# A fused attention and feed-forward kernel: the step orders of four engines are written anew

## The diff under test

Four strings that hold the orders of the steps are replaced; products, tiles, buffers and `FILL` are as before. The wait that is added to `f_r` is the one that `f_k` already has, since `f_r` may now come ahead of it. Cut to the stretches that differ most (PE is TensorE):

```diff
 TENSOR_ORDER
-pair:0.0 pair:0.1 pre_n2:0 pair:1.0 pair:1.1 pre_len:0 pre_v:0 pair:2.0 pair:2.1 pre_turn:2 pair:3.0 pair:3.1 pv:0.0
-pv:0.1 pair:4.0 pair:4.1 pre_proj:2 pair:5.0 pv:1.0 pv:1.1 pv:2.0 pair:5.1 pair:6.0 pv:2.1 pv:3.0 pv:3.1 pv:4.0 pair:6.1
+pair:0.0 pair:0.1 pre_n2:0 pair:1.0 store:0 pair:1.1 pre_turn:2 pre_v:0 pre_len:0 pair:2.0 pair:2.1 pre_proj:2 pair:3.0
+pair:3.1 pair:4.0 pv:0.0 pv:0.1 pair:4.1 pair:5.0 pv:1.0 pv:1.1 pv:2.0 pair:5.1 pv:2.1 pair:6.0 pv:3.0 pair:6.1 pv:3.1
...
-pair:9.0 pair:9.1 pre_n2:1 pair:10.0 evac:0 pair:10.1 evac:1 pre_v:1 comb:1 pair:11.0 pair:11.1 pv:8.0 pv:8.1 pv:9.0
+pv:13.1 evac:2 pair:15.0 pair:15.1 f_turn:F1.0 pre_v:1 pair:16.0 pv:14.0 pv:14.1 pv:15.0 pair:16.1 pair:17.0 f_k:F1.0
...
-comb:4 c_q:0 c_k:0 pair:22.0 pair:22.1 pv:20.0 pv:20.1 pv:21.0 pair:23.0 pv:21.1 pair:23.1 c_score:0.0 pair:24.0 pv:22.0
-pv:22.1 pair:24.1 f_turn:F1.1 pair:25.0 pv:23.0 pv:23.1 evac:5 pv:24.0 pair:25.1 pair:26.0 comb:5 c_v:0 c_score:0.1
-pair:26.1 pair:27.0 pv:24.1 pv:25.0 pv:25.1 evac:6 pv:26.0 pair:27.1 pair:28.0 c_pturn:0.0 f_k:F1.1 pv:26.1 pv:27.0
-pv:27.1 pair:28.1 pair:29.0 f_r:F1.1 f_turn:F1.2 f_v:F1.1 pair:29.1 comb:6 c_pturn:0.1 f_k:F1.2 c_pv:0.0 pair:30.0
-pair:30.1 f_r:F1.2 c_pv:0.1 f_v:F1.2 pair:31.0 pair:31.1 pv:28.0 pv:28.1 pv:29.0 pv:29.1 pv:30.0 pv:30.1 pv:31.0 pv:31.1
-c_turn:1 c_turn:2 comb:7 c_k:1 c_k:2 c_q:1 evac:7 c_v:1 c_q:2 c_score:1.2 c_v:2 c_score:1.3 f_turn:F1.3 f_turn:F2.0
+c_turn:0 comb:6 pair:30.0 pair:30.1 c_q:0 f_r:F1.2 f_v:F1.2 c_k:0 pair:31.0 pair:31.1 pv:28.0 pv:28.1 pv:29.0 pv:29.1
+pv:30.0 pv:30.1 pv:31.0 pv:31.1 evac:7 c_turn:1 c_score:0.0 c_score:0.1 comb:7 c_turn:2 c_k:1 c_q:1 c_pturn:0.0 c_v:0
+store:2 c_v:1 c_pturn:0.1 c_score:1.2 c_pv:0.0 c_k:2 c_q:2 f_turn:F1.3 c_pv:0.1 c_score:1.3 f_turn:F1.4 c_score:2.0
 VECTOR_ORDER
-pre_norm:2 pre_sel:1 pre_n2:0 pre_xn:2 pre_len:0 pre_sel:2 pre_v:0 pre_bits:0 pre_turn:2 evac:0 comb:0 comb_total:0
-pre_proj:2 comb_rec:0 evac:1 comb_ctx:0 pre_n2:1 pre_v:1 comb_add:0 comb:1 comb_total:1 comb_rec:1 comb_ctx:1 comb_add:1
+pre_sel:1 pre_sel:2 pre_xn:2 pre_n2:0 pre_turn:2 pre_v:0 pre_len:0 pre_bits:0 evac:0 pre_proj:2 comb:0 fold
+comb_total:0 evac:1 comb_rec:0 comb_ctx:0 comb_add:0 pre_n2:1 pre_len:1 comb:1 comb_total:1 comb_rec:1 comb_ctx:1
 SCALAR_ORDER
-pair:0.0 pair:0.1 pair:1.0 pair:1.1 pre_v:0 pair:2.0 pair:2.1 pair:3.0 pair:3.1 pair:4.0 pair:4.1 pair:5.0 pre_proj:2
+pre_sel:2 pair:0.0 pair:0.1 pair:1.0 pair:1.1 pre_v:0 pair:2.0 pair:2.1 pair:3.0 pair:3.1 pair:4.0 pre_proj:2 pair:4.1
 POOL_ORDER
-pre_norm:0 pre_norm:1 pre_xn:0 pre_turn:0 pre_xn:1 hash_weights v_bias:0 pre_norm:2 pads pre_bits:0 f_norm:F1.0
+pre_norm:0 pre_norm:1 pre_xn:0 pre_turn:0 pre_xn:1 hash_weights pre_norm:2 pads v_bias:0 pre_bits:0 f_norm:F1.0
 f_r:
                     if N.name not in u.fold:
                         pe.wait_ge(N.mixed, mixed(plan, N, u))
+                    else:
+                        pe.wait_ge(fold_ready, 1)
+                        pe.wait_ge(N.xT_ready, u.i + 1)
```

More of the change, by code:

```diff
@@ L109 @@
 pre_norm:0 pre_norm:1 pre_xn:0 pre_turn:0 pre_xn:1 pre_turn:1 pre_proj:0 pre_proj:1 pre_sel:0 pre_sel:1 pre_sel:2
-pair:0.0 pair:0.1 pre_n2:0 pair:1.0 pair:1.1 pre_len:0 pre_v:0 pair:2.0 pair:2.1 pre_turn:2 pair:3.0 pair:3.1 pv:0.0
-pv:0.1 pair:4.0 pair:4.1 pre_proj:2 pair:5.0 pv:1.0 pv:1.1 pv:2.0 pair:5.1 pair:6.0 pv:2.1 pv:3.0 pv:3.1 pv:4.0 pair:6.1
-pair:7.0 pv:4.1 pv:5.0 pv:5.1 store:0 pair:7.1 store:1 comb:0 pair:8.0 pv:6.0 pair:8.1 pv:6.1 pv:7.0 pv:7.1 store:2
-pair:9.0 pair:9.1 pre_n2:1 pair:10.0 evac:0 pair:10.1 evac:1 pre_v:1 comb:1 pair:11.0 pair:11.1 pv:8.0 pv:8.1 pv:9.0
@@ new lines @@
+pair:3.1 pair:4.0 pv:0.0 pv:0.1 pair:4.1 pair:5.0 pv:1.0 pv:1.1 pv:2.0 pair:5.1 pv:2.1 pair:6.0 pv:3.0 pair:6.1 pv:3.1
+pv:4.0 store:1 pair:7.0 pair:7.1 pv:4.1 pv:5.0 pair:8.0 comb:0 pair:8.1 pv:5.1 pv:6.0 pv:6.1 pair:9.0 pair:9.1 pv:7.0
+pv:7.1 evac:0 pv:8.0 pv:8.1 pair:10.0 pair:10.1 pre_n2:1 pair:11.0 pair:11.1 pv:9.0 pv:9.1 pair:12.0 evac:1 pre_len:1
+comb:1 pair:12.1 pv:10.0 pv:10.1 pair:13.0 pair:13.1 pv:11.0 pv:11.1 pair:14.0 pv:12.0 pv:12.1 pair:14.1 pv:13.0
+pv:13.1 evac:2 pair:15.0 pair:15.1 f_turn:F1.0 pre_v:1 pair:16.0 pv:14.0 pv:14.1 pv:15.0 pair:16.1 pair:17.0 f_k:F1.0
@@ new lines @@
+pair:17.1 pv:15.1 pv:16.0 pv:16.1 evac:3 pair:18.0 pair:18.1 pv:17.0 pv:17.1 pair:19.0 comb:2 comb:3 pair:19.1 f_v:F1.0
+pair:20.0 f_r:F1.0 pair:20.1 pair:21.0 pv:18.0 pv:18.1 pair:21.1 pv:19.0 pv:19.1 pair:22.0 pv:20.0 pair:22.1 pv:20.1
+pair:23.0 pv:21.0 pv:21.1 pair:23.1 pair:24.0 pv:22.0 pv:22.1 pair:24.1 f_turn:F1.1 comb:4 pair:25.0 evac:4 pv:23.0
+pv:23.1 pair:25.1 evac:5 pair:26.0 pv:24.0 pv:24.1 pair:26.1 comb:5 f_k:F1.1 f_r:F1.1 pair:27.0 pair:27.1 pv:25.0
+pv:25.1 pv:26.0 pv:26.1 pair:28.0 pair:28.1 pv:27.0 pv:27.1 f_v:F1.1 f_turn:F1.2 pair:29.0 evac:6 pair:29.1 f_k:F1.2
@@ new lines @@
+c_turn:0 comb:6 pair:30.0 pair:30.1 c_q:0 f_r:F1.2 f_v:F1.2 c_k:0 pair:31.0 pair:31.1 pv:28.0 pv:28.1 pv:29.0 pv:29.1
+pv:30.0 pv:30.1 pv:31.0 pv:31.1 evac:7 c_turn:1 c_score:0.0 c_score:0.1 comb:7 c_turn:2 c_k:1 c_q:1 c_pturn:0.0 c_v:0
+store:2 c_v:1 c_pturn:0.1 c_score:1.2 c_pv:0.0 c_k:2 c_q:2 f_turn:F1.3 c_pv:0.1 c_score:1.3 f_turn:F1.4 c_score:2.0
+f_k:F1.3 store:3 f_r:F1.3 store:4 f_k:F1.4 f_r:F1.4 f_v:F1.3 c_pturn:1.2 f_v:F1.4 c_pturn:1.3 c_score:2.1 c_pv:1.2
+c_pturn:2.0 c_pv:1.3 f_turn:F2.0 c_v:2 c_turn:3 c_turn:4 c_k:3 c_q:3 c_v:3 c_k:4 c_pv:2.0 c_pturn:2.1 c_q:4 c_score:3.2
@@ L128 @@
+f_k:F2.0 c_pv:2.1 c_v:4 c_score:4.3 f_turn:F2.1 c_pturn:3.2 f_v:F2.0 f_r:F2.0 c_pv:3.2 c_pturn:4.3 f_k:F2.1 f_r:F2.1
+f_turn:F2.2 c_pv:4.3 f_k:F2.2 f_r:F2.2 f_turn:F2.3 f_v:F2.1 f_turn:F2.4 f_v:F2.2 f_k:F2.3 f_k:F2.4 f_r:F2.3 f_v:F2.3
 f_r:F2.4 f_v:F2.4
@@ L131 @@
 VECTOR_ORDER = """
-pre_norm:0 pre_norm:1 pre_xn:0 pre_turn:0 pre_xn:1 hash_weights pre_turn:1 hash_sums pre_proj:0 pre_proj:1 pre_sel:0
-pre_norm:2 pre_sel:1 pre_n2:0 pre_xn:2 pre_len:0 pre_sel:2 pre_v:0 pre_bits:0 pre_turn:2 evac:0 comb:0 comb_total:0
-pre_proj:2 comb_rec:0 evac:1 comb_ctx:0 pre_n2:1 pre_v:1 comb_add:0 comb:1 comb_total:1 comb_rec:1 comb_ctx:1 comb_add:1
-f_norm:F1.0 f_aggr:F1.0 f_xn:F1.0 fold pre_len:1 pre_bits:1 f_sq:F1.0 evac:2 f_v:F1.0 comb:2 comb_total:2 f_add:F1.0
-comb_rec:2 c_norm:0 evac:3 comb_ctx:2 c_aggr:0 c_xn:0 comb_add:2 evac:4 comb:3 comb_total:3 comb_rec:3 comb_ctx:3
@@ L137 @@
[L137 to L146, removed]
@@ L147 @@
-f_norm:F2.4 f_aggr:F2.4 f_sq:F2.1 f_xn:F2.4 f_sq:F2.2 f_v:F2.1 f_add:F2.1 f_sq:F2.3 f_v:F2.2 f_add:F2.2 f_sq:F2.4
-f_v:F2.3 f_add:F2.3 f_v:F2.4 f_add:F2.4
+pre_norm:0 pre_norm:1 pre_xn:0 pre_turn:0 pre_xn:1 pre_turn:1 hash_weights hash_sums pre_proj:0 pre_proj:1 pre_sel:0 pre_norm:2
+pre_sel:1 pre_sel:2 pre_xn:2 pre_n2:0 pre_turn:2 pre_v:0 pre_len:0 pre_bits:0 evac:0 pre_proj:2 comb:0 fold
+comb_total:0 evac:1 comb_rec:0 comb_ctx:0 comb_add:0 pre_n2:1 pre_len:1 comb:1 comb_total:1 comb_rec:1 comb_ctx:1
@@ new lines @@
+comb_add:1 f_norm:F1.0 evac:2 f_aggr:F1.0 f_xn:F1.0 pre_v:1 pre_bits:1 f_sq:F1.0 evac:3 comb:2 comb_total:2 comb_rec:2
+comb_ctx:2 f_v:F1.0 f_add:F1.0 comb_add:2 comb:3 evac:4 comb_total:3 comb_rec:3 comb_ctx:3 c_norm:0 comb_add:3
+f_norm:F1.1 f_aggr:F1.1 f_xn:F1.1 comb:4 evac:5 comb_total:4 f_turn:F1.1 comb_rec:4 f_mix:F1.1 comb_ctx:4 comb_add:4
+comb:5 comb_total:5 comb_rec:5 comb_ctx:5 comb_add:5 f_sq:F1.1 f_norm:F1.2 c_aggr:0 f_aggr:F1.2 f_xn:F1.2
+c_xn:0 evac:6 f_v:F1.1 f_add:F1.1 c_norm:1 f_sq:F1.2 comb:6 c_aggr:1 c_xn:1 comb_total:6 c_k:0 comb_rec:6 f_v:F1.2
@@ new lines @@
+comb_ctx:6 f_add:F1.2 c_norm:2 comb_add:6 c_aggr:2 c_xn:2 evac:7 c_score:0.0 c_score:0.1 comb:7 comb_total:7 c_k:1
+comb_rec:7 comb_ctx:7 c_pturn:0.0 comb_add:7 f_norm:F1.3 c_pturn:0.1 f_aggr:F1.3 f_norm:F1.4 c_score:1.2 f_xn:F1.3
+c_pv:0.0 f_aggr:F1.4 c_k:2 f_turn:F1.3 f_xn:F1.4 f_mix:F1.3 c_score:1.3 c_pv:0.1 c_pturn:1.2 c_score:2.0 f_sq:F1.3
+f_norm:F2.0 f_sq:F1.4 f_v:F1.3 f_aggr:F2.0 f_v:F1.4 f_add:F1.3 c_norm:3 f_xn:F2.0 f_add:F1.4 c_aggr:3 c_norm:4
+c_pturn:1.3 c_aggr:4 c_pturn:2.0 c_score:2.1 c_xn:3 c_pv:1.2 c_xn:4 c_pturn:2.1 c_pv:1.3 f_turn:F2.0 f_norm:F2.1 c_k:3
@@ L149 @@
+c_k:4 f_aggr:F2.1 c_pv:2.0 f_mix:F2.0 c_score:3.2 c_pv:2.1 f_xn:F2.1 f_sq:F2.0 c_score:4.3 f_norm:F2.2 f_turn:F2.1
+f_aggr:F2.2 c_pturn:3.2 f_mix:F2.1 c_pv:3.2 f_xn:F2.2 f_v:F2.0 c_pturn:4.3 f_add:F2.0 f_norm:F2.3 f_sq:F2.1 c_pv:4.3
+f_aggr:F2.3 f_norm:F2.4 f_aggr:F2.4 f_xn:F2.3 f_sq:F2.2 f_xn:F2.4 f_v:F2.1 f_add:F2.1 f_v:F2.2 f_sq:F2.3 f_add:F2.2
+f_sq:F2.4 f_v:F2.3 f_add:F2.3 f_v:F2.4 f_add:F2.4
 """
 SCALAR_ORDER = """
-pre_norm:0 pre_norm:1 pre_xn:0 pre_turn:0 pre_xn:1 pre_proj:0 pre_proj:1 pre_sq:0 pre_sel:0 pre_sel:1 pre_sq:1 pre_sel:2
@@ L163 @@
-f_k:F2.2 f_r:F2.2 f_turn:F2.4 f_k:F2.3 f_k:F2.4 f_r:F2.3 f_r:F2.4
+pre_norm:0 pre_norm:1 pre_xn:0 pre_turn:0 pre_xn:1 pre_proj:0 pre_proj:1 pre_sq:0 pre_sel:0 pre_sel:1 pre_sq:1
+pre_sel:2 pair:0.0 pair:0.1 pair:1.0 pair:1.1 pre_v:0 pair:2.0 pair:2.1 pair:3.0 pair:3.1 pair:4.0 pre_proj:2 pair:4.1
```

(16 more changed lines are left out.)

## What the kernel has to compute

```
x = hidden_states                        # (16, 512, 128), float32
x = x + hash_attention(layernorm(x))     # 16 heads of 8; softmax(q q^T / sqrt(8) + mask) v,
                                         # mask: 0 where the hash bits of query and key agree, else -10000
x = x + ffn(layernorm(x))                # F1: sigmoid(xr W_r) * (relu(xk W_k)^2 W_v),
                                         # xr, xk: mixes of each token with the one before it
x = x + causal_attention(layernorm(x))   # one head of 128
x = x + ffn(layernorm(x))                # F2, the same weights
```

## Baseline

| | before |
|---|---|
| time, median of 3 runs | 125.27 us (124.81 to 125.59) |
| slowest and fastest core of the profiled execution | 123.4 us, 120.6 us |
| TensorE busy (matmul) | 112.5 us, 91% |
| VectorE busy | 79.5 us, 64% |
| ScalarE busy | 89.5 us, 73% |
| of it the 64 exponentials | 62.1 us |
| GpSimd busy | 24.9 us, 20% |

### Profiler output for the unedited kernel

How to read it: one execution, slowest core, us unless ns; L and a number is a source line. 1 busy time by engine, 2 the same in 40 slices (tenths; PEclk the granted TensorE clock), 3 DMA queues, 4 the chain that set the end, 5 groups by cost and what they waited for, 6 DMA issues and landing times.

```text
span 123.4 us, 3186 instructions; the slowest of 8 cores (120.6 to 123.4 us)
## 1 busy us (share of the span) xinstructions
PE 112.5 (91%) x1137; PEld 66.1 (54%) x1137; DVE 79.5 (64%) x306; ACT 89.5 (73%) x154; POOL 24.9 (20%) x39
## 2 busy tenths in 40 slices
PE   6797975999999999999999999999989999999950
PEld 2144551423444646553455346458648689879940
DVE  2585799200256569946429625869599999998760
ACT  4127799274898999999999999989933694474520
POOL 3262613100000020630200200120450503331200
PEclk9999997556999999999999999999999999999998
DMA  3882612203103122210000000000000000000132
GB/s 76 175 215 85 168 35 76 78 0 90 43 0 85 32 99 92 92 40 0 0 5 0 0 8 0 0 5 0 0 5 0 3 0 5 0 3 0 45 100 43
DMA packets 4771, 5.25 MB, mean 43 GB/s; under 512 B 400, under 2 KB 4240, under 8 KB 4752
## 3 DMA queue, kind: packets, MB, share of 16 engines
q1 hardware_dynamic: 4752, 5.01, 14.6%
HBM read 3.17 MB, written 1.84 MB: 41 GB/s over the span
## 4 chain that ended last, share of the span: by engine, by line
PE 58%; DVE 16%; issue 12%; POOL 4%; DMA 3%; ACT 2%; SPq 1%; DVEq 0%; POOLq 0%; ACTq 0%
PE banks L732 18%; PE banks L713 9%; PE banks L826 3%; POOL rstd L558 3%; DVE xn L565 3%; DMA x_all<-x 3%; PE banks L633 3%; PE banks L781 3%; PE banks L654 2%; PE banks L745 2%; PE banks L758 2%; PE banks L676 2%; PE banks L673 2%; PE banks L759 2%; DVE stats L958 2%
## 5 line engine op out<-in xcount | busy, mean ns | idle before, releaser
L906 ACT ACTIVATE e_buf<-banks 128x1024 f32<-128x1024 f32 x64 | 62.1, 1030 | 8.4 <-PE banks L713 7.8
L732 PE MATMUL banks<-e_buf,v_aug 128*32 128x256 f32 x512 | 34.9, 404 | 0.4 <-POOL v_aug L573 0.4
L558 POOL TENSOR_TENSOR rstd<-mean_var,minus_half 128x2 f32<-128x2 f32 (+2 forms) x18 | 12.3, 683 | 77.4 <-DVE mean_var L965 54.8
L713 PE MATMUL banks<-q,k 32*128 32x256 f16 x256 | 20.4, 285 | 2.1 <-ACT e_buf L906 1.0
L732 PEld LDWEIGHTS banks<-e_buf,v_aug 128*32 128x32 f32 x512 | 14.7, 114 | 13.8 <-issue 6.2
L713 PEld LDWEIGHTS banks<-q,k 32*128 32x128 f16 x256 | 6.5, 93 | 18.6 <-ACT e_buf L906 11.0
L1092 DVE COPY u_sb<-banks 128x512 f32<-128x512 f32 x8 | 5.5, 683 | 16.3 <-PE banks L732 16.3
L565 DVE TENSOR_SCALAR xn<-x_all,mean_var,rstd 128x128 f32<-128x128 f32 x32 | 11.1, 395 | 3.9 <-POOL rstd L558 3.5
L958 DVE BATCH_NORM_STATS2 stats<-x_all 128x6 f32<-128x128 f32 x32 | 7.8, 283 | 2.8 <-DMA x_all<-x 2.4
L633 PE MATMUL banks<-ident,xn 128*128 128x128 f32 x32 | 7.1, 306 | 0.6 <-issue 0.3
L1175 DVE SCALAR_TENSOR_TENSOR gated<-gate,banks 128x256 f32<-128x256 f32 (+1 forms) x10 | 3.7, 365 | 4.1 <-PE banks L781 2.7
(11 more groups left out here) (133 smaller groups left out, 180.0 us busy)
## 6 DMA issues: line engine op xcount, KB each, us to landing
halves_dram<-hi SPq DMA_DIRECT2D x6, 128.0 KB, 2.3
k<-halves_dram SPq DMA_DIRECT2D x6, 128.0 KB
q<-halves_dram SPq DMA_DIRECT2D x6, 128.0 KB
halves_dram<-lo SPq DMA_DIRECT2D x4, 128.0 KB, 2.6
rest_in<-w_rest SPq DMA_DIRECT2D x1, 448.0 KB, 6.7
out<-x_all SPq DMA_DIRECT2D x3, 128.0 KB, 1.8
attn_in<-w_attn SPq DMA_DIRECT2D x1, 277.0 KB, 4.7
x_all<-x SPq DMA_DIRECT2D x2, 128.0 KB, 2.9
```

What stands on the lines that cost most here:

```text
L558: nc.gpsimd.tensor_tensor(rstd[:, N.i, b, tiles], mean_var[:, N.i, b, tiles, 1], minus_half[:, 0:len(ts)], ALU.pow).then_inc(N.pow_ready, 1)
L713: last = nc.tensor.matmul(s_buf[pair][:, h, r * u.width:(r + 1) * u.width], k16[own, u.b, q, (kt0 + r) * P:(kt0 + r + 1) * P], q16[own, u. ...
L732: last = nc.tensor.matmul(to[32 * h:32 * h + 32, at * u.width:(at + 1) * u.width], v_aug[:, u.b, kt, q * HQ + h, :], e_buf[:, n % E_BUFS, ...
L906: nc.scalar.activation(e_buf[:, n % E_BUFS, 2 * pair:2 * pair + 2, :], s_buf[pair], ACT.Exp, scale=SCALE_A / SPLIT ** 2).then_inc(HA.exp_d ...
```

## On the chip

The kernel now needs 1.5% more time.

| | before | after |
|---|---|---|
| time, median of 20 runs each | 124.88 us | 126.14 us |
| after / before, undisturbed runs | | 1.015, 95% interval 1.012 to 1.018 |
| cores of the profiled execution | 120.6 to 123.4 us | 121.4 to 124.5 us |
| VectorE busy on the slowest core | 79.5 us | 81.4 us |
| first value product behind the first exponential, median core | 8.6 us | 12.3 us |

The forecast was 122.9 us, faster. The kernel became slower by 1.5%.

What follows compares the result with a forecast made beforehand. From 15 to 30 us it took slow TensorE as the bound, or ScalarE's idle time if the clock stays up. 125.27 less 3.2 plus 0.8 gave 122.9 us, range 120.4 to 125.4.

Steps and rivals of the forecast that it cites:

- TensorE sets the pace from 15 to 30 us because it runs at half clock: Where the change acts first: TensorE works 3.14 of 5 us from 15 to 20, half clock from 20 to 30.
- The second batch's projection moves into a stretch where TensorE idled, and 2.1 to 4.6 us come off, 3.2 taken: Ahead of the first value products: about 2.1 us off if the clock falls, 4.6 if it stays up; 3.2 taken.
- A gain of 3.2 us is there to be had: Gain from filling TensorE's idle stretch ahead of the first value products, taken between 2.1 and 4.6 us.
- The causal attention's unit 0, moved into the end, costs 0.8 us: Its scores, transpositions and products move from the exponentials into the end, where VectorE has no room: 0.8 us, an estimate.
- The way to the slower side: Clock falls anyway, VectorE's copy ahead of hash bits delays value products, end costs over 3 us: about 126.8 us; slower 0.11.

## Afterwards

### Why the prediction was wrong

The main cause of the slowdown is GpSimd's order. The change moved its two additions of the value bias (L594, 1.3 us each) to where VectorE normalises the second batch and, later, F1's first unit. VectorE's four normalisations went from 1.40 to 3.11 us, the two of F1 from 0.60 to 1.56 us. Of the first growth 0.94 us is the addition's: with the two additions put back the four took 2.17 us. The other 0.77 us comes with GpSimd's zeroing of the pads (L597, 1.6 us): before, the first normalisation started in the middle of it; in VectorE's new order it starts just behind the zeroing's start and lasts as long. With the two additions alone put back, the new kernel took 1.0016 of the time before [0.998, 1.006], where it had taken 1.015; with the two alone moved in the old kernel, that took 1.020 [1.013, 1.028]. The loss is told against what the new order would otherwise have given: from the first exponential to VectorE's last addition the mean core took 105.4 us before, 106.7 in the new kernel and 104.8 with the two additions put back.

The forecast said 122.9 us, in a range of 120.4 to 125.4. Step by step:

- *TensorE sets the pace from 15 to 30 us because it runs at half clock.* This held from 20 to 30 us, where the slowest core before had 0.50 of its clock. From 15 to 20 it did not: there the clock was 0.98, TensorE idled 1.86 of the 5 us and ScalarE was busy for 4.46. After, the slowest core has 0.59, 0.50 and 0.54 in the three 5 us stretches from 15 to 30.
- *The second batch's projection moves into a stretch where TensorE idled, and 2.1 to 4.6 us come off, 3.2 taken.* This is the step that failed. The projection needs the second batch transposed, and that needs VectorE's normalisations. TensorE stood for 2.3 us waiting for them, on core 3 and on the slowest core alike, with the value projection and the lengths of the hash queued behind in its list. On the slowest core the clock fell at that wait, at about 16 us where it had fallen at about 20 in the kernel before, and the projection still took 2.08 us. The first value product came 12.3 us behind the first exponential, not 8.6. GpSimd's order was in the diff, and no term was made of it; that GpSimd is busy for only 20% of the span does not say what its instructions run beside.
- *A gain of 3.2 us is there to be had.* It was not, even without GpSimd. With the biases and the zeroing of the pads both out of the way, all normalisations took 0.34 us and the kernel 0.997 of before [0.993, 1.001], about 0.4 us, which the interval does not tell from nothing; from the first exponential to VectorE's last addition the mean core took 104.3 us where it had taken 105.4. On five of eight cores TensorE then waited 0.9 to 2.6 us for the rows that the DMA fetches for `pair:4`, which the new order puts ahead of the first value products. How much of the missing gain that wait holds was not tried.
- *The causal attention's unit 0, moved into the end, costs 0.8 us.* Too much. The end grew by 2.5 us, but the stretch of the exponentials shrank by nearly as much: with everything behind `pair:8` put back, it was 85.5 us from quad 8's first exponential to the last addition instead of 85.7. TensorE was busy for 54.0 of 55.1 us ahead of that end and 29.7 us in it, so work moved from one full stretch of it to another cost next to nothing here.
- *The way to the slower side.* Its first half came true (the clock falls all the same, the first value products come later), for another reason: VectorE's copy ahead of the hash bits takes 0.7 us, and the old preparation order with GpSimd's new one was still at 1.013 [1.007, 1.019]. Its second half, a fuller end that costs over 3 us, did not. Its 126.8 us is no sum of its terms either, since 125.27 and over 3 us are over 128; that the measured 126.14 lies near it is luck.

The clock has a part in what came back, but not in the difference from the kernel before. On the mean core TensorE spent 6.4 us at half clock between the first exponential and that of quad 8 before, 5.5 us in the new kernel and 3.5 us with the additions put back. How the 1.3% that came back divides between the wait itself and the clock after it stays open, and so does how it divides between the two additions. In the new kernel nearly all of it lies ahead of quad 8; in the old kernel with the two moved, more than half of what its profile shows (0.8 of 1.4 us) lies behind it, where TensorE waited 0.8 us for F1's normalisation.

### What to carry to other kernels

When an order is rewritten, lay the lists of GpSimd and VectorE side by side and ask which instruction of one now runs beside which of the other; an engine that is busy for a fifth of the time can still hold up the one that everything waits for. Look for VectorE instructions that have kept their shape and got longer, and whether they end where GpSimd's end. An engine's idle slot can take a job only if what the job needs is there by then, and what stands behind it in the list waits with it.

### What the runs showed of the hardware

- A normalisation (scalar operands, float32, 128x128 from and to SBUF) took 0.34 us alone. Beside one GpSimd instruction it did not slow down in proportion, it ended with it: in the new kernel the first started at 14.39 and took 1.586 us, to 15.97; GpSimd's zeroing ran from 14.30 to 15.89. F1's took 1.3 us beside an addition of 1.28 us on another batch's tokens, so shared data is not the reason. By the Trainium skill, "SBUF — State Buffer", section "Who interferes with whom", VectorE in a two-port mode (which tensor-scalar operations can enter when their operands meet its conditions) and GpSimd take turns on a shared pair of ports, whoever comes first holds it for the whole instruction, and the other fully blocks. The ends agree, to 0.1 us.
- Not every VectorE instruction is held. In the kernel before, on core 3, the copy of the lengths out of TensorE's result (L1062) started at 14.89 us, inside GpSimd's zeroing from 14.17 to 15.78, and took 0.22 us; in the new kernel it ran while GpSimd stood still and took 0.20 us.
- Cores of one execution differ by 3 us with the same program, before and after, along with their granted clock: 121.4 us at 0.986, 124.5 us at 0.945. The mean clock is not all of it: before, two cores at 0.971 and 0.972 took 120.6 and 122.0 us. In the profile before and after, all of the half clock ahead of the last microseconds lies in the first 31 us.
